# Unread products on TensorE at three places of a two-layer attention and feed-forward kernel

### Which function is being tuned?

```python
x = x + xattn0(layernorm(x), ctx)          # no rotation of the queries
x = x + ternary_ffn(layernorm(x))          # weights rounded to -1, 0, 1
x = x + xattn1(layernorm(x), ctx)          # q_big rotated before W_qr
h = layernorm(x)                           # second layer's experts
probs = softmax(h @ gate_w.T)              # 8 logits a token
rw, sel = top_k(probs, 2)
wm = sum(one_hot(sel) * rw)
routed = einsum(silu(h @ gate_e.T) * (h @ up_e.T), down_e, wm)
shared = (silu(h @ sg.T) * (h @ su.T)) @ sd.T
out = x + routed + sigmoid(h @ shared_gate.T) * shared
```

### What does the change do?

A helper issues products of the identity with the first 512 columns of k1 into a bank whose content nothing reads afterwards. `turn_x(2)` issues five into bank 4 after each pair of tiles, and waits first for all prep groups to have been read from the banks (a wait that the queries behind it had already). Four go into bank 5 ahead of the logits, and six into bank 5 ahead of the routing weights' transposes.

```diff
+            def warm(at, count):
+
+                for n in range(count):
+                    pe.matmul(bank(at), identb[:, :], k1[:, 0:512], start=True, stop=True)
+
-            def turn_x(n):
+            def turn_x(n, fill=0):
...
                     last.then_inc(ln_turned[n], 1)
+                    if fill:
+                        warm(4, fill)
...
                 pe.wait_ge(d_route, 48)
+                warm(5, 4)
                 for i in range(TT):
...
                 gate_up(1)
+                warm(5, 6)
                 turn_routing()
...
             ternary()
-            turn_x(2)
+            pe.wait_ge(prep_out[1], len(PREP[1]))
+            pe.wait_ge(prep_low[1], len(PREP[1]))
+            turn_x(2, fill=5)
             queries1()
```

### Where does the old version spend its time?

The page is one execution under the profiler, slowest core; times in us unless marked ns, Lnnn a source line. Parts: engine busy times, 40 slices in busy tenths (PEclk is TensorE's granted clock), DMA queues, the critical chain, the costliest instruction groups (busy, mean ns, idle before and its releaser), DMA issues.

```text
span 1449.4 us, 47233 instructions
## 1 busy us (share of the span) xinstructions
PE 1337.4 (92%) x15534; PEld 870.7 (60%) x15788; DVE 935.0 (65%) x2668; ACT 1016.2 (70%) x1818; POOL 768.7 (53%) x709
## 2 busy tenths in 40 slices
PE   6998999999999998677998899999999999879998
PEld 6644666666666667344333566666666666745554
DVE  6678556556556556778987855555555555675565
ACT  2678888888888884453666888888888888631111
POOL 5154666666666672001886567667667667620000
PEclk9999999999999999889999999999999999979999
DMA  9200000000000005000001000000000000300000
GB/s 302 87 2 2 2 0 0 0 0 0 0 0 0 0 1 204 0 1 30 1 0 48 14 2 0 0 0 0 0 0 0 0 0 1 130 1 1 0 16 15
DMA packets 5887, 31.19 MB, mean 22 GB/s; under 512 B 841, under 2 KB 2889, under 8 KB 3529
## 3 DMA queue, kind: packets, MB, share of 16 engines
q1 hardware_dynamic: 5828, 30.35, 6.0%
HBM read 29.30 MB, written 1.05 MB: 21 GB/s over the span
## 4 chain that ended last, share of the span: by engine, by line
POOL 39%; PE 24%; issue 23%; DVE 7%; ACT 3%; POOLq 1%; DMA 1%; SPq 0%; DVEq 0%; ACTq 0%
POOL r_w L419 38%; PE psum L1096 2%; PE psum L1097 2%; PE psum L1095 2%; PE psum L829 1%; PE psum L831 1%; PE psum L830 1%; PE psum L1128 1%; PE psum L870 1%; POOLq L418 1%; PE psum L761 1%; PE psum L1131 1%; PE psum L1130 1%; DVE pr L1205 1%; PE psum L872 1%
## 5 line engine op out<-in xcount | busy, mean ns | idle before, releaser
L419 POOL TENSOR_TENSOR r_w<-pr 128x512 bf16<-128x512 f32 x512 | 540.9, 1058 | 290.1 <-ACT pr L572 277.2
L572 ACT ACTIVATE pr<-psum 128x512 f32<-128x512 f32 x768 | 456.8, 597 | 85.3 <-PE psum L931 54.8
L952 PE MATMUL psum<-v,r_w 128*128 (+2 forms) x3328 | 380.5, 192 | 0.0
L948 PE MATMUL psum<-v,pr 128*128 (+1 forms) x3072 | 355.6, 193 | 4.3 <-DVE r_ctx L1254 2.8
L950 PE MATMUL psum<-v,pr 128*128 (+1 forms) x3072 | 351.4, 193 | 0.0
L948 PEld LDWEIGHTS psum<-v,pr 128*128 128x128 bf16 x3072 | 288.5, 97 | 102.3 <-issue 37.3
L931 PE MATMUL psum<-r_q,k 65*128 (+2 forms) x832 | 316.9, 381 | 19.5 <-issue 9.3
L950 PEld LDWEIGHTS psum<-v,pr 128*128 128x128 bf16 x3072 | 283.4, 97 | 69.6
L952 PEld LDWEIGHTS psum<-v,r_w 128*128 128x128 bf16 (+1 forms) x3328 | 307.4, 98 | 0.0
L1223 DVE CUSTOM_DVE_ANT_0 r_w<-psum,r_w 128x401 bf16<-128x401 f32 x512 | 293.7, 577 | 0.4 <-issue 0.3
L561 ACT ACTIVATE r_w<-psum 128x401 bf16<-128x401 f32 x512 | 258.8, 508 | 14.9 <-PE psum L905 6.7
(11 more groups left out here) (263 smaller groups left out, 2249.7 us busy)
## 6 DMA issues: line engine op xcount, KB each, us to landing
r_q<-in_wq SPq DMA_DIRECT2D x2, 2048.0 KB, 21.5
r_q<-in_kcq SPq DMA_DIRECT2D x2, 1536.0 KB, 21.3
r_w<-in_ff SPq DMA_DIRECT2D x3, 1024.0 KB, 8.4
r_q<-in_down SPq DMA_DIRECT2D x2, 1088.0 KB, 11.9
r_w<-in_gate SPq DMA_DIRECT2D x2, 1056.0 KB, 6.3
r_q<-in_up SPq DMA_DIRECT2D x2, 1056.0 KB, 6.4
r_ctx<-in_wo SPq DMA_DIRECT2D x1, 2048.0 KB, 32.3
r_q<-in_wo SPq DMA_DIRECT2D x1, 2048.0 KB, 12.4
```

The costliest lines, as they stand in the source:

```text
L419: nc.gpsimd.tensor_tensor(exp_low[0:rows, slot, :], exp_f[slot][0:rows], exp_high[slot][0:rows], ALU.subtract).then_inc(low_pool[l], 1)
L572: nc.scalar.activation(exp_f[SLOT_OF[t]][0:ROWS[t]], psum[0:ROWS[t], BANK_OF[t], :], ACT.Exp).then_inc(exp_done[l], 1)
L948: pe.matmul(psum[:, 4, at:at + V1], high, vt[:, 0:V1], start=t == 0 and j == 0, stop=False, skip_group_check=True)
L952: last = pe.matmul(psum[:, 4, at:at + V1], low, vt[:, 0:V1], start=False, stop=t == LT - 1, skip_group_check=True)
```

### How fast was the old version?

| | before |
|---|---|
| profiled execution | 1451.53 us, span 1449.4 us, mean granted clock 0.985 |
| PE / DVE / ACT / POOL busy | 92% / 65% / 70% / 53% of the span |
| granted clock 675–680, 680–685 us | 1.00, 1.00 |
| granted clock 1275–1280, 1280–1285, 1285–1290 us | 1.00, 0.51, 0.50 |
| granted clock 1290–1295, 1295–1300, 1300–1305 us | 0.62, 1.00, 0.66 |

### What did the forecast say?

TensorE waits at three stretches on chains of short transposes, casts and DVE steps; full queries give nothing back. Terms 3.3 + 1.5 + 0 made about 5 us, 0.3%: predicted 1461 us, range 1450 to 1468, within 1% at 0.94.

### Faster or slower?

Slower: a run takes 0.51% more time than it did.

| | before | after |
|---|---|---|
| median | 1455.62 us (9 runs, 1448.59 to 1459.02) | 1462.35 us (9 runs, 1459.95 to 1464.81) |
| ratio, 95% interval | | 1.0051 [1.0032, 1.0070] |
| profiled execution | 1451.53 us, span 1449.4 us | 1459.95 us, span 1457.9 us |

The change costs 0.0051 x 1455.6 = 7.4 us, with an interval of 4.7 to 10.2 us: the kernel is slower by more than the noise, and by less than 1%.

What follows compares the result with a forecast made beforehand.

Steps and rivals of the forecast that it cites:

- the first term: At the second queries: waits and products make the queries start near 681.0 us, plus 3.3 us, not given back.
- the second: Ahead of the logits: 1.5 us in the sum; four products cost about 1.7 us, logits probably stay slow.
- the delay of the transposes: Second queries: transposes wait until 674.43 us, 2 us later; the last ends near 679.6 instead of 675.45.
- a clock of 1.00: At the second queries: granted clock already 1.00, so products 0.21 us apart have nothing to win.
- The rival: Logits: four products restore the clock early, up to 2.5 us sooner; with further gains about 1455 us; no separate chance.
- a later clock dip: After the routing transposes: dip to 0.66 may be spared, worth about 1 us, against up to 0.6 us delay.

### Why was the prediction right in its outcome, and where its steps missed?

The forecast was about 5 us slower, within 1%: 3.3 us at the second queries, 1.5 us ahead of the logits, nothing net ahead of the routing transposes. Measured were 7.4 us (4.7 to 10.2), and the time lay inside the range. In the two profiled executions the same places took 4.35 us and 0.77 us more. There the first term was too small and the second too large, so that they nearly sum to the forecast is in part luck.

**The main cause is the start of the second queries.** With that part of the change alone the kernel took 1.0037 [1.0022, 1.0053] times as long as before, 5.4 of the 7.4 us. The part moves two waits ahead of the transposes and puts five products behind each pair of tiles. The waits alone, with no product added, gave 1.0024 [1.0007, 1.0040]; the products alone, in another bank and without the waits, gave 1.0000 [0.9986, 1.0013]. By these medians the waits cost more than the products, but the intervals overlap, and in the trace of the whole change each delays the transposes by 2.2 us. How the loss divides between them is not settled.

**Overlooked: the wait was longer than the products needed.** The two waits are for all 28 prepared groups to have been read from their banks; in the trace of before the last reading ends at 674.43 us. But the products went into bank 4 only. Of the last four groups, which stand in banks 4 to 7 in turn, those of banks 4 and 5 had been read by 671.98 us, ahead of the first transposes at 672.48. A wait for bank 4 alone would not have held the transposes in that trace. No run shows such a kernel.

**Right: the delay of the transposes.** The forecast said that they would start about 2 us later and that three groups of products would push the last of them back by another 2 us. The trace has 2.2 us more ahead of the first (TensorE idle for 3.21 us instead of 1.00) and 2.2 us more from the first to the last.

**Mis-sized: what those 4.4 us cost.** The forecast took the queries' first product as the end of the stretch, 3.3 us late, as copies and subtractions would be less held up than the transposes. Counted from the last down products ahead of it (669.14 us before, 670.41 after), that product came 3.66 us late (677.71 and 682.64). The forecast also let the rotation table's load move only as far as that product, though by its own numbers the last transpose, behind which the load is issued, moved by 4.15 us. The load's issue moved by 4.42 us (675.48 and 681.17), and the load takes 4.8 us to land. Before, it landed almost together with the product that VectorE waited for, and the first rotation started at 680.35. After, the load lands last, and the first rotation starts on its arrival at 685.97. From the last down products to that start it was 11.21 us and became 15.56: 4.35 us instead of 3.3. The Trainium skill, DMA: Bandwidth & Descriptors, "Anatomy of one DMA", puts a transfer issued by GpSimd at about 2.0 us plus its bytes over 436 GB/s. That makes an estimate of 4.4 us for 1 MB; this load is issued by SyncE, and the trace has 4.8.

**Missed: the hoisted waits can lower the clock.** The forecast said that a clock of 1.00 had nothing to win there and did not ask whether the change could lose it. Of three traces with the waits moved up, two show a fall to half speed right behind the 3.21 us of waiting: with the second queries alone 0.66 over 675 to 680 us, and with the waits alone 0.54 and then 0.78 over the next 5 us. The third, that of the whole change, and the five traces without the moved waits show none there. Where the clock fell, the stretch from the last down products to the first rotation was longer by 1.8 us with the products (17.35 against 15.56) and by 2.0 us without them (14.40 against 12.4, an estimate: 11.21 as before plus the 1.2 us by which the waits alone would move the last transpose). Products put in to hold the clock had brought along a wait that the fall followed in two traces of three.

**Right: the four products ahead of the logits are added work on half a clock.** The forecast was about 1.7 us and logits that stay slow; with these alone the logits started 1.7 us later and lasted 6.84 us against 7.00, and the kernel took 1.0010 [0.9998, 1.0023]. The rival, a clock brought back inside the logits, is not seen: the granted clock was 0.50 throughout. Products of 512 columns follow one another by 0.43 us on the low clock (the first gate products before, 1289.21 and 1289.64) and by 0.22 us on the full one (the second queries' first two, 677.71 and 677.93). That is what the Trainium skill says, TensorE: Matmul & The Clock Gate, "Wait — 56ns, not 53.3ns?": 426.7 ns cold and 215.7 ns warm.

**Right in its balance, uncertain in its sum: the six ahead of the routing transposes.** They were forecast to cancel out: up to 0.6 us late, and a later clock dip spared. With these alone the time was 0.9999 [0.9986, 1.0013]: the transposes started 8.35 us after the end of the logits instead of 7.56, 0.8 us late, and a clock dip behind them was spared, which took 1.54 us off the way from the third block of gate products to the first down product (3.02 against 4.56). But the sparing is not sure: with the four and the six together the dip came all the same, that way took 5.6 us, and the two late places cost 1.0024 [1.0009, 1.0039], 3.5 us instead of the forecast 1.5. In the trace of the whole change they cost 0.77 us. So the share of the two late places in the 7.4 us lies somewhere between; with the 5.4 us of the second queries the parts add up to 8.9 us, which the intervals allow.

**Open.** The traces of the whole change and of both late places alone have an up part of the ternary stage that is 3.3 to 3.7 us longer than the 35.0 us of the six others, with the clock at 0.83 from 610 to 630 us. It lies ahead of all that was changed. In these two the clock had come back from its fall ahead of that part 4.6 and 4.4 us after the first up product, and in the six others 3.6 to 4.1 us after it. This speaks for chance in the timing rather than for the change; with one trace of each it is not settled.

The same holds of the 2.1 us that the whole change loses between the first rotation and the last transposes, where nothing was changed. All eight traces follow the clock at the start of the second attention: with 0.95 over 785 to 820 us that stretch took 599.8 to 600.4 us in three, with 0.90 it took 601.2 in one, and with 0.85 it took 602.1 to 602.4 in four. Two of those four differ from the kernel before only behind that stretch.

It is also open why the products without the waits, 2.2 us longer in their stretch, cost nothing in the median. Their trace does not win the time back anywhere, so the equal medians do not show these products to be free.

### What carries over to other kernels?

Before putting filler products into a wait, see which bank they write and who reads it last, and wait for that reader alone: here a wait for all readers held up the work that the other engines hang on by 2.2 us. Look at the loads that are issued behind that work too, since a 1 MB load that was issued 4.4 us later started the rotation 4.35 us later. Where the clock was full already, the fill had nothing to give. Where it was low already, a fill of 1.7 us made the trace 1.5 us longer in its stretch and did not bring the clock back.

### What did the runs show of the hardware that was not expected?

With only the four products ahead of the logits added, products of nine columns kept TensorE busy for all of 5 us (5.00 of 1285 to 1290 us), and the clock stayed at 0.50; it came back only after the wide gate products had begun. A wait of 3.21 us in an otherwise busy stretch was followed by half a clock in two of three traces and not in the third, though the third has the same instructions in this stretch as one of the two. And the same unchanged stage, the ternary up part, took 35.0 us in some executions and 38.2 to 38.7 us in others: about as much as the parts of this change cost, so that one trace could not have told them apart.
